# Deeper scan rings, B rows by DMA, and the first token half normed and routed in the scan's last quarter

**Trace summary.** The page is one execution under the profiler, slowest core; times in us unless marked ns, Lnnn a source line. Parts: engine busy times, 40 slices in busy tenths (PEclk is TensorE's granted clock), DMA queues, the critical chain, the costliest instruction groups (busy, mean ns, idle before and its releaser), DMA issues.

```text
span 454.3 us, 4459 instructions
## 1 busy us (share of the span) xinstructions
PE 373.3 (82%) x1494; PEld 161.0 (35%) x1494; DVE 333.5 (73%) x327; ACT 199.6 (44%) x238; POOL 250.7 (55%) x135
## 2 busy tenths in 40 slices
PE   1578898177978898887879879888987899999994
PEld 0556633033333333333333333333743223333331
DVE  2866608269899999999998997999664666556553
ACT  1427337953334443443333333442067334554552
POOL 2300001048898989999898987996200253443443
PEclk9958899779899999999998999999996999999998
DMA  9300002253434534544444444442410000000001
GB/s 177 97 2 0 2 0 65 83 169 134 150 139 162 168 137 159 178 145 139 140 139 141 158 163 132 151 160 69 123 52 0 0 1 1 0 0 1 0 1 46
DMA packets 21092, 40.72 MB, mean 90 GB/s; under 512 B 8256, under 2 KB 12352, under 8 KB 21072
## 3 DMA queue, kind: packets, MB, share of 16 engines
q1 hardware_dynamic: 18400, 39.20, 26.7%
q10 hardware_dynamic: 2672, 1.26, 1.5%
HBM read 38.61 MB, written 1.05 MB: 87 GB/s over the span
## 4 chain that ended last, share of the span: by engine, by line
PE 34%; POOL 27%; DVE 22%; issue 7%; ACT 7%; DMA 1%; DVEq 0%; SPq 0%; POOLq 0%
POOL arena L356 18%; PE PA L853 13%; DVE arena L1161 11%; POOL xnT L367 8%; PE PB L894 5%; PE PB L780 3%; PE PB L884 2%; PE PA L672 2%; DVE dt L1254 2%; PE PA L707 2%; PE PB L707 2%; PE PA L805 1%; PE PB L692 1%; ACT arena L529 1%; DMA xsb<-in_x 1%
## 5 line engine op out<-in xcount | busy, mean ns | idle before, releaser
L780 PE MATMUL PB<-arena,cst 128*128 128x512 f32 x252 | 123.8, 614 | 30.2 <-POOL arena L356 30.2
L1161 DVE TENSOR_TENSOR_SCAN arena<-arena,PA 128x1024 f32<-128x1024 f32 x44 | 100.6, 2286 | 8.6 <-ACT arena L529 7.4
L381 POOL TENSOR_TENSOR xnT<-xnT,tmpB 128x512 f32<-128x512 f32 x32 | 40.6, 1270 | 89.6 <-DVE tmpB L1262 89.6
L356 POOL TENSOR_TENSOR arena<-arena 128x1024 f32<-128x1024 f32 x32 | 75.1, 2354 | 13.3 <-DVE arena L1161 13.0
L780 PEld LDWEIGHTS PB<-arena,cst 128*128 128x128 f32 x252 | 45.9, 191 | 93.7 <-POOL arena L356 51.4
L1156 DVE TENSOR_TENSOR PA<-u,PA 128x1024 f32<-128x1024 f32 x44 | 53.4, 1213 | 15.0 <-PE PA L770 15.0
L538 ACT COPY xnT<-PB 128x1024 f32<-128x1024 f32 x20 | 20.2, 1012 | 92.5 <-PE PB L763 92.5
L367 POOL TENSOR_TENSOR xnT<-u,xnT 128x1024 f32<-128x1024 f32 x20 | 47.1, 2353 | 15.9 <-ACT xnT L538 15.9
L1254 DVE TENSOR_TENSOR dt<-dt,PA 128x1024 f32<-128x1024 f32 x24 | 29.3, 1221 | 31.2 <-ACT dt L594 31.2
L612 PE MATMUL PB<-cst 128*128 128x512 f32 x104 | 52.1, 593 | 0.0
L529 ACT ACTIVATE arena<-dt,Aneg 128x1020 f32<-128x1020 f32 x44 | 48.2, 1142 | 7.9 <-DVE arena L1161 7.9
(11 more groups left out here) (226 smaller groups left out, 410.4 us busy)
## 6 DMA issues: line engine op xcount, KB each, us to landing
arena<-bc_rows SPq DMA_DIRECT2D x32, 512.0 KB, 3.8
v<-bc_rows SPq DMA_DIRECT2D x16, 512.0 KB, 3.7
xsb<-bc_rows SPq DMA_DIRECT2D x16, 512.0 KB, 3.7
u<-in_w SPq DMA_DIRECT2D x3, 512.0 KB, 5.1
arena<-in_kband ACTq DMA_DIRECT2D x2, 272.0 KB, 7.4
xsb<-in_x SPq DMA_DIRECT2D x2, 256.0 KB, 5.1
row<-in_rows SPq DMA_DIRECT2D x1, 512.0 KB, 5.9
early_w<-in_w SPq DMA_DIRECT2D x4, 128.0 KB, 4.6
```

What stands on the lines that cost most here:

```text
L356: nc.gpsimd.tensor_tensor(prod[:, k, :], hst[:, k, :], csb[m % CRING], ALU.mult).then_inc(s_prod, 1)
L381: nc.gpsimd.tensor_tensor(acc[:, cols], acc[:, cols], tmpB[:, cols], ALU.add).then_inc(s_acc, 1)
L780: last = nc.tensor.matmul(PB[:, HALF + q * BANK:HALF + (q + 1) * BANK], ident, prod[:, k, q * BANK:(q + 1) * BANK], start=False, stop=stop ...
L1161: nc.vector.tensor_tensor_scan(scan_order(hst[:, k, :], d), scan_order(decay, d), scan_order(slot, d), 0.0, ALU.mult, ALU.add).then_inc(s_ ...
```

**Starting point.**

| | us |
|---|---|
| time, median of 3 (lowest to highest) | 452.33 (450.82 to 454.66) |
| profiled execution, own time | 456.08 |
| its span | 454.3 |
| TensorE matmuls busy | 373.3 (82%) |
| VectorE busy | 333.5 (73%) |
| ScalarE busy | 199.6 (44%) |
| GpSimd busy | 250.7 (55%) |
| granted TensorE clock, mean | 0.951 of full |

**Task.**

```
def mamba(x):                    # 128 inner channels, 16 states, sequences of 16
    xs, z = split(x @ in_proj.T)
    xs = silu(conv(xs) + conv_b);  dt = softplus(...)
    dA = exp(dt[..., None] * A);  dBu = dt[..., None] * B[:, :, None, :] * xs[..., None]
    hs = scan(h = dA * h + dBu)
    y = (einsum('blds,bls->bld', hs, C) + xs * D) * silu(z)
    return y @ out_proj.T
x = x + conv_gates(group_norm(x));  t = tokens(x)
n = layer_norm(t) * gamma + beta
t = t + mamba_f(n) + flip(mamba_b(flip(n))) + n
n = layer_norm(t)                # the result is t = t + experts(n)
top_probs, top_idx = top_k(softmax(n @ gate_w + gate_b), 2)      # renormed
dispatch = sum(one_hot(top_idx) * top_probs)
experts = einsum(einsum(silu(n @ w1[e]) * (n @ w2[e]), w3[e]), dispatch)
```

**Patch.** Scan: decays get a ring of 4, states and products rings of 3, and the product is added 3 units later (was 2). The B rows of the units that GpSimd prepares come by DMA instead of from TensorE and ScalarE; there are 22 such units instead of 20. The `stay_warm` matmuls are gone from the scan and from what follows it. Tail: the token halves are placed so that projection, norm, logits and choice of the first half need only phases 0 to 2 of the scan, and are done within its last 12 units; their operands lie in PSUM (`side`). The experts run by halves, first all 16 for one half, then all 16 for the other; the second half's projection, norm and choice stand between steps 2 and 16. Dispatch rows are written to DRAM and spread by DMA (a ring of 4).

```diff
+PAIRS = (0, 2, 1, 3)
+DRING = 4
+OUT_AT = (52, 53, 54, 55)
-SHARED = tuple(range(2, 60, 3))
+SHARED = tuple(range(2, 50, 3)) + (50, 53, 55, 57, 59, 61)
-CRING = 4
+CRING, HRING, LAG = 4, 3, 3
...
+        side = PB[:, BANK:2 * BANK]
+        gb = arena[:, 4, :].rearrange("p (k n) -> p k n", k=2)
+        dring = arena[:, 6:8, :].rearrange("p a (k n) -> p (a k) n", k=2)
...
 # sync
+                if m == 2 * NS + CRING:
+                    ... (w3 of the 12 late experts, w12 of 4 of them)
                 sp.dma_start(csb[k], ... C row ...).then_inc(s_cin[k], 16)
+                for j in shared_from(m):
+                    if j:
+                        sp.wait_ge(s_pdb, j)
+                    sp.dma_start(bsb, ... B row ...).then_inc(s_bin, 16)
...
+            for e in range(4, LATE, 4):
+                if e == 4:
+                    sp.wait_ge(s_h, UNITS)
+                sp.dma_start(lw12[:, e:e + 4, :], ...)
+            sp.wait_ge(s_prod, UNITS)
+            for n in range(2 * NE):
+                q, e, k = n // NE, n % NE, n % DRING
+                if e == 0:
+                    sp.wait_ge(s_drow, 16 * (q + 1))
+                if n >= DRING:
+                    sp.wait_ge(s_gat, n - DRING + 1)
+                for b in range(BH):
+                    sp.dma_start(dring[b * CH:(b + 1) * CH, k, :], ... dispatch row of e ...).then_inc(s_dbc[k], 16)
+                if n == NE + DRING:
+                    store(sp, 0)
+            store(sp, 1)
...
 # scalar
-            def shared_b(j):
-                nc.scalar.copy(bsb, PB[:, 0:HALF]).then_inc(s_bpc, 1)
+                if m == 57:
+                    square(0)
+                elif m == 59:
+                    root(0)
+                elif m == 62:
+                    copy_xf(0)
...
+            gap_tanh(0)
+            silu(0)
+            dispatch_rows(0)
+            for i in range(1, 2 * NE):
+                silu(i)
+                if i == 1:
+                    copy_base(0)
+                elif i == 6:
+                    square(1)
+                elif i == 7:
+                    root(1)
+                elif i == 8:
+                    copy_base(1)
+                elif i == 10:
+                    copy_xf(1)
+                elif i == 14:
+                    gap_tanh(1)
+                elif i == 15:
+                    dispatch_rows(1)
...
 # tensor
-                if m % 3 and m < UNITS - 1:
-                    pe.wait_ge(s_bpc, min(m // 3 + 1, len(SHARED)))
-                    stay_warm(PB[:, 0:BANK], 1)
+                if m in OUT_AT:
+                    out_proj_tile(OUT_AT.index(m))
+                elif m == 61:
+                    turn_xf(0)
+                elif m == 62:
+                    logits(0)
...
+            pe.wait_ge(s_h, UNITS - 1)
+            first_factor(0)
+            for m in range(UNITS - LAG, UNITS - 1):
+                add_state(m, m == UNITS - 2)
+            pe.wait_ge(s_h, UNITS)
+            second_factor(0)
+            turn_dispatch(0)
+            for n in range(1, 2 * NE):
+                if n == EARLY:
+                    pe.wait_ge(s_lwt[0], 16 * 4)
+                elif n == EARLY + 4:
+                    pe.wait_ge(s_lwt[1], 16 * 2)
+                first_factor(n)
+                second_factor(n)
+                if n == 1:
+                    turn_base(0)
+                if n <= 2:
+                    pe.wait_ge(s_y, 6 + n)
+                down(n - 1)
+                ... (n 2, 3: out_proj_tile 4 to 7; 6: turn_base(1); 9: turn_xf(1); 11: logits(1); 15: turn_dispatch(1))
...
 # vector
+                if m == 55:
+                    project(0)
+                    centre(0)
+                elif m == 57:
+                    variance(0)
+                elif m == 59:
+                    inverse(0)
+                    normalise(0)
+                elif m == 61:
+                    top_one(0)
+                    top_one_place(0)
+                elif m == 62:
+                    top_two(0)
+                    top_two_place(0)
...
+            dispatch(0)
+            hide(0)
+            gate_last(0)
+            hide(1)
+            gate_last(1)
+            gather(0)
+            for i in range(2, 2 * NE):
+                hide(i)
+                gather(i - 1)
+                ... (i 4: project(1); 5: centre; 6: variance; 7: inverse; 8: normalise; 11 to 13: the choice; 14: dispatch(1))
+            gather(2 * NE - 1)
```

More of the change, by code:

```diff
@@ L235, in half_groups, with place, little, half_cols @@
             return ap[:, h * G // 2:(h + 1) * G // 2]
-        def early_half(n):
-            h = (n + 1) % 2
-            return slice(h * HALF, (h + 1) * HALF)
+        def place(b, t):
+            return (BH * (t // 4) + b) * BANK + (t % 4) * P
+        def little(i):
+            return side[:, i * TILES:(i + 1) * TILES]
+        def half_cols(ap, h):
+            return ap[:, h * BANK:(h + 1) * BANK]
         block = ctx.enter_context(nc.Block())
@@ L371, in _ @@
                     shared_dbu(j)
-                product(m, m % 2, m < 2)
-            def add_out(n, q, first):
-                cols = slice(q * BANK, (q + 1) * BANK)
+                product(m)
+            for n in range(2 * NE):
+                if n % NE == 0:
+                    pool.wait_ge(s_acc0, n // NE + 1)
                 pool.wait_ge(s_gat, n + 1)
[L379 to L388, removed]
+                if n % NE:
+                    pool.wait_ge(s_acc, n)
+                nc.gpsimd.tensor_tensor(half_cols(acc, n // NE), half_cols(acc, n // NE), gb[:, n % 2, :], ALU.add).then_inc(s_acc, 1)
         @block.scalar
@@ new lines, in root, with copy_base, copy_xf @@
+            def root(h):
+                act.wait_ge(s_fv, h + 1)
+                nc.scalar.activation(half_groups(ln[:, 4, :], h), little(1), ACT.Sqrt).then_inc(s_froot, 1)
+            def copy_base(h):
+                act.wait_ge(s_baseT, h + 1)
+                act.wait_ge(s_prod, UNITS)
+                nc.scalar.copy(half_cols(acc, h), PB[:, 0:BANK]).then_inc(s_acc0, 1)
+            def copy_xf(h):
+                act.wait_ge(s_xfT, h + 1)
+                nc.scalar.copy(half_cols(xfT, h), side).then_inc(s_xfsb, 1)
@@ new lines, in gap_tanh, with dispatch_rows @@
+            def gap_tanh(h):
+                act.wait_ge(s_m21, h + 1)
+                nc.scalar.activation(half_groups(ln[:, 6, :], h), little(4), ACT.Tanh, scale=0.5).then_inc(s_e21, 1)
+            def dispatch_rows(h):
+                act.wait_ge(s_dT, h + 1)
+                nc.scalar.copy(half_cols(dd, h), side[0:BH * NE, :]).then_inc(s_dsb, 1)
+                act.wait_ge(s_dsb, h + 1)
+                act.dma_start(bass.AP(tensor=drows.tensor, offset=h * BANK, ap=[[HALF, BH * NE], [1, BANK]]), half_cols(dd, h)
+                              ).then_inc(s_drow, 16)
@@ L566, in _ @@
[L566 to L577, removed]
-            nc.scalar.copy(dsp[0:64, :], drem[0:64, :]).then_inc(s_dmid, 1)
@@ L596, in silu_expert, with silu @@
-            def silu_expert(e, first):
-                for q in range(2):
-                    silu(2 * e + q, q, first)
-                    copy_spread(2 * e + (q - 1), 1 - q)
-            silu_expert(EARLY, True)
-            with act.Fori(EARLY + 1, NE) as e:
-                silu_expert(e, False)
-            copy_spread(2 * NE - 1, 1)
+            def silu(n):
+                act.wait_ge(s_h1, n + 1)
+                if n >= 2:
+                    act.wait_ge(s_hid, n - 1)
+                nc.scalar.activation(sil[:, n % 2, :], PA[:, 0:HALF], ACT.Silu).then_inc(s_sil, 1)
@@ L780, in add_state, with out_proj_tile, turn_base, turn_xf @@
                     last = nc.tensor.matmul(PB[:, HALF + q * BANK:HALF + (q + 1) * BANK], ident,
-                                            prod[:, k, q * BANK:(q + 1) * BANK], start=False, stop=stop, skip_group_check=True)
+                                            prod[k][:, q * BANK:(q + 1) * BANK], start=False, stop=stop, skip_group_check=True)
                 last.then_inc(s_sum, 1)
+            def out_proj_tile(t):
+                for b in range(BH):
+                    g = (t % 4) * BH + b
+                    for d in range(2):
+                        if d == 1:
+                            pe.wait_ge(s_y, 5 + t // 4 * 2 + (b if t >= 4 else 1))
+                        last = nc.tensor.matmul(side[:, g * CH:(g + 1) * CH], zs[:, d, place(b, t):place(b, t) + P], outT[:, d, :],
+                                                start=(d == 0), stop=(d == 1), skip_group_check=True)
+                last.then_inc(s_o, 1)
+            def turn_base(h):
+                pe.wait_ge(s_t2, h + 1)
+                for t in range(4 * h, 4 * h + 4):
+                    last = nc.tensor.transpose(PB[:, (t % 4) * P:(t % 4 + 1) * P], base[:, t, :], ident)
+                last.then_inc(s_baseT, 1)
+            def turn_xf(h):
+                pe.wait_ge(s_xf, h + 1)
```

(213 more changed lines are left out.)

309 lines of the change are left out of this document (77 added, 232 removed).

**Outcome.** Change in run time: -7.0%.

The changed kernel took 425.37 us (median of 4, 419.53 to 426.63) against 453.5 us before (median of 4, 450.82 to 456.14), a ratio of 0.938. The ratios with intervals in this document leave out runs that are more than 1.5% above the fastest of their kernel, here 426.61 and 426.63 us: 421.8 against 453.5 us is 0.930, with a 95% interval of 0.917 to 0.944. The profile shows the execution of 426.61 us, which shares the lowest granted clock of the four (0.906; the fastest had 0.932 and a span of 417.7 us, where the profiled one has 424.8).

The account below looks back on a forecast made before the run. VectorE was taken to set the scan's pace and TensorE the expert steps; -33.5 (behind the scan) - 6.5 (steps) + 9 (second half) + 4 (dispatch rows) + 3 (scan) = -24 us, so 428 us, range 416 to 440.

Parts of the forecast that it names:

- the gain lies behind the scan: Between last scan and first hidden product: 35.65 us of norm, logits and choice shrink to about 2 us, 33.5 us off.
- the scan at 3 us longer in net: In the scan, on VectorE: added work outweighs the work given to GpSimd and the waits won back, by 3 us.
- added VectorE work: In the scan's last quarter: one token half's projection sum, norm, first and second choice, some 8 us of VectorE.
- what deeper rings win back: In the scan: only part of VectorE's 8.6 us of idle time before its 44 scans can be won back.
- the group that had been counted: VectorE's idle time before the 44 scans whose product GpSimd does not form, 8.6 us in all.
- a shorter step: Expert loop, set by TensorE: a step falls from 3.11 to about 2.9 us, 6.5 us less over 31 steps.
- the second half's chain: Between expert steps: projection, norm, turns and choice, about 7 us TensorE and 10 us VectorE, partly hidden, cost 9 us.
- the dispatch rows: First rows go to DRAM and return before the first weighting, ahead of the third hidden product: 4 us more.
- The feared case: Scan: TensorE's lower clock and slower GpSimd products add 25 us or more, time 455 us; chance of slower 0.04.
- the expectation that it would hold: In the scan: TensorE has room without fillers and B spreads, and its clock was expected to hold; no size given.

**Why the prediction was right, and where it missed.**

**The main cause.** The forecast was 24 us less, from 452 to 428 us; measured were 453.5 us before and 425.4 after, 28 us less. It said that the gain lies behind the scan, where 35.65 us of norm, logits and choice stood between the last scan and the first hidden product, and that about 2 us would be left. 2.37 us are left. With the same chain, at its new half width, put back behind the scan, these 2.37 us are 24.8 us, the scan takes 9.4 us less, and the kernel took 437.3 us. So 22 of the 33 us come from running the chain under the scan, for a rent of 9.4 us there: operations of 0.69 us and less are cheap there, and the 7.1 and 3.8 us in which the chain waits for TensorE behind the scan are no wait of VectorE under it, as none of its waits in the scan is for the chain. The other 11 us come with the narrower chain and what else the kernel changed there.

By stages of the profiled executions, the scan began 2.3 us earlier (nothing was forecast), took 0.4 us less (3 more), the gap behind it fell by 33.3 us (33.5), and the rest took 6.5 us more (6.5): 29.5 us in all.

**Where it missed: the scan.** The prediction put the scan at 3 us longer in net: some 8 us of added VectorE work, less 2.4 us for two units given to GpSimd, and less what deeper rings win back, which it held to be only part of 8.6 us and which comes to 2.6 us in its sum. The added work was sized rightly (8.9 us in the timeline; the scan was 9.4 us shorter with the chain put behind it). The relief was not: VectorE's waits behind the start of the first scan fell from 14.3 to 7.2 us, by 7.1. Nearly all of it lies in the group that had been counted. Fourteen short waits for a decay, 5.9 us in all, are gone. The waits before the B products, which the prediction did not count, are ten of 7.6 us in all before and three of 7.2 us after; ahead of the scan the one before the first B product fell from 7.4 to 4.7 us, and this is how the scan began earlier.

The scan's part alone (deeper rings, later additions, B rows by DMA, no fillers), on the kernel before, shortened the scan by 8.9 us, started it 2.7 us earlier, and took the kernel from 452.5 to 442.5 us. With decays, states and products in rings of two in the changed kernel, and products added two units later instead of three, 7.6 us came back in the scan and it took 432.3 us, so without the depth and the later addition the relief is gone. But what came back are waits for a B spread and for GpSimd's products. The waits for decays stayed away even then, but for 0.3 us, so they did not hang on the depth of the ring; ScalarE's B copies, gone in both kernels, may be the cause, which was not tried by itself.

**The steps of the experts: the sum right by luck, its terms wrong.** The prediction took 6.5 us off for a shorter step and gave 13 back (9 for the second half's chain, 4 for the dispatch rows), 6.5 more in net; the stretch from the first to the last hidden product grew from 92.5 to 99.0 us, 6.5 more. But the saving is only 1.7 us. A late step went from 3.12 to 2.93 us as forecast (2.9), but the steps between the first eight hidden products took 2.51 us each before, as their first factors and SiLUs had been made while VectorE chose the experts; most of this is gone. The rate of a late step had been multiplied by all 31. And 8.2 us are given back (99.0 less 31 times 2.93) instead of 13: VectorE's part of the second half's chain nearly all fits between the steps, and TensorE's part shows. Two steps with 16 projection matmuls each in the trace take 4.85 us. The trip of the dispatch rows through DRAM costs waits of 1.25 and 0.78 us, one for each half, not 4. The two errors, 4.8 us each, cancel.

The first three hidden products before, and the two waits for dispatch rows after:

```profile
353.69 1.22 DVE L1254 TENSOR_TENSOR dt<-arena,PA 128x1024 f32<-128x1024 f32 x1 [2.08 <-PE PA L853]
...
356.21 1.22 DVE L1254 TENSOR_TENSOR dt<-arena,PA 128x1024 f32<-128x1024 f32 x1 [0.18 <-PE PA L853]
...
358.72 1.22 DVE L1254 TENSOR_TENSOR dt<-arena,PA 128x1024 f32<-128x1024 f32 x1 [0.54 <-PE PA L853]
```

```profile
324.12 0.69 DVE L1289 TENSOR_TENSOR arena<-PB,arena 128x512 f32<-128x512 f32 x1 [1.25 <-DMA arena<-dispatch_rows]
...
377.75 0.69 DVE L1289 TENSOR_TENSOR arena<-PB,arena 128x512 f32<-128x512 f32 x1 [0.78 <-DMA arena<-dispatch_rows]
```

Timeline of TensorE in the changed kernel, one step with 16 projection matmuls (L806): start us, duration us.

```profile
326.51 1.99 PE L860 MATMUL PA<-xin,early_w 64*128 64x512 f32 x8
328.43 1.08 PE L884 MATMUL PB<-dt,early_w 128*64 128x512 f32 x4
329.44 2.00 PE L806 MATMUL PB<-wp,zs 128*128 128x64 f32 x16
331.37 1.99 PE L860 MATMUL PA<-xin,u 64*128 64x512 f32 x8
```

**The feared case.** It was said that TensorE without fillers might fall to the lower clock all through the scan and fall behind, and GpSimd's products slow down under VectorE's small operations, 455 us. The products did not: beside the chain's operations they took 2.34 to 2.39 us. The clock did fall, from 0.98 to 0.88 in the mean of the scan, against the expectation that it would hold; that was a miss. TensorE is busy for 165 of 220 us there, and the scan as a whole got no longer. What shows is at the ends of the three phases, where TensorE idles until VectorE has gated a phase and then adds the D term (`xs * D`) with four matmuls (two in the program: the trace has two for each on f32) in 3.78 us, where the kernel before took 1.98 or 1.99: VectorE waits 7.2 us in three places. With a filler matmul back in two of three units these were 5.5 us, the clock was 0.96, and the kernel took 423.7 us, which is not told apart from the changed kernel's four times (419.5 to 426.6). So no run here shows what the lower clock costs.

The Trainium skill says in TensorE: Matmul & The Clock Gate, "HAM oscillation", that gaps between bursts of matmuls drop the clock, so that each next burst begins at the lower one; by that rule, the trace agrees at the end of each phase (idle for 3.31, 4.93 and 2.15 us, then 3.78 us for the four matmuls). But the last gap alone does not decide it: with rings of two, four such matmuls took 1.98 us behind 2.92 us of idle time, and before the change 1.99 behind 2.58.

What stays uncertain is the single execution. Two profiles differed by 3.25 us in the same code ahead of the scan, and the four executions of the changed kernel span 417.7 to 424.8 us. So a difference of spans of a few us is not accounted for here, and of the stages only the large terms are safe.

**What to carry to other kernels.**

A chain of small dependent steps between engines costs its turns beside its operations. Put it in slices under a stage that one engine sets, and price it there at that engine's own time in it (9 us here, for 22 saved); halving its width behind the stage saved 11. Before saying what a deeper ring is worth, add up every group of waits of the engine that sets the pace, also the ones not beside its costliest operation, and say of each what else could cause it. And a rate read from late steps holds for early ones only where nothing was prepared for them.

**What the runs showed of the hardware.**

A VectorE operation with both operands in SBUF and a GpSimd operation that reads SBUF slow each other. The changed kernel's timeline shows one operation of VectorE with two operands in SBUF (L1109), one with an operand in PSUM (L1151), and GpSimd's products beside them:

```profile
104.03 2.34 POOL L401 TENSOR_TENSOR xnT<-u,xnT 128x1024 f32<-128x1024 f32 x1
104.87 2.58 DVE L1109 TENSOR_TENSOR dt<-dt,u 128x1024 f32<-128x1024 f32 x1
106.34 3.33 POOL L390 TENSOR_TENSOR arena<-arena,xsb 128x1024 f32<-128x1024 f32 x1
107.38 1.22 DVE L1151 TENSOR_TENSOR PA<-u,PA 128x1024 f32<-128x1024 f32 x1
```

The same sum on `dt` and `u` took 1.22 us at 83.16 us, while GpSimd stood idle. Here it took 2.58 us and ended 1.1 us after GpSimd's first product, and GpSimd's next one took 3.33 us instead of 2.35. With an operand in PSUM, VectorE kept 1.22 us beside GpSimd. The Trainium skill says in SBUF — State Buffer, "Who interferes with whom", that a VectorE operation whose two inputs lie in SBUF contends with GpSimd's reads; by that rule, the trace agrees. The chain's operations have an operand in PSUM (`side`) or read SBUF only once. Those of 128x512 took 0.66 to 0.69 us under the scan, as against 0.69 us before with GpSimd idle, and GpSimd's products beside them took 2.34 to 2.39 us. That the place in PSUM is the reason is argued: a variant with the chain's operands in SBUF was not run.
